# One pipeline for an attention tail and the state space entry behind it

### What is the reference?

```python
alpha = ee / (denom[dst] + 1e-16)                 # softmax over the edges of a node
agg = segment_sum(h[src]*alpha, dst) + b_gat
scores = layernorm(agg).reshape(M, HEADS, 4).mean(1)
w = softmax(top_k(scores, 2))                     # gates of the 4 experts, two of them zero
out = sum over e of g[e] * (gelu(x@W1[e]+b1[e])@W2[e]+b2[e])    # + x, the residual
...
n1 = layernorm(x, 1e-6); n2 = layernorm(n1, 1e-5)*ln_w + ln_b    # entry: xs
dt = softplus(n2 @ W_dt + dt_bias)
```

### What was edited?

The entry becomes a class `Entry` whose stages run inside the first tail's tile loop, on tiles that the tail has just finished and that are still in SBUF; the second tail runs the same loop without them. Stage j of the entry works on tile k-2-j at step k. The blend is shared: ScalarE makes scaled copies of two experts' blocks, VectorE blends the other two, TensorE adds all three. Both work on tile k+1 at step k. A gate group is 32 blocks; its work is cut in pieces at `yield`, done at steps 2, 4, 5, 6 and 7 of eight. SP issues loads ahead of the stores of earlier tiles, and the stores of `xs` and `dt` move from GpSimd's queue to SP's. A norm keeps its logarithm in the tile of the squares. PSUM banks and some SBUF tiles of the tail's set-up are used again by the entry.

```diff
@@ Norm.__init__
-        self.log=room.sb(name+"_log",[P,2,T])
+        self.log=self.sq
@@
-GROUP=64
+GROUP=32
@@ class Entry (new; its stages are those of mamba_in)
+        self.n1=Norm(...,lambda i,par:x[:,par,:],lambda e,i,par: e.wait_ge(added,i+1),...)
+        def free(e,i,par):
+            if i>=2: e.wait_ge(self.xs_put[par],i//2*16)
+            self.stepped.before(e,i,2)
+    def step(self,t,stages,order):
+        for j in order:
+            i=t-2-j
+            if 0<=i<TILES: stages[j](i,i%2)
+    def store(self,sp,i):
+        if i<0: return
+        self.affine.of(sp,i)
+        sp.dma_start(self.xs_out[:,at:at+T],self.xs[:,i%2,:]).then_inc(self.xs_put[i%2],16)
+        self.softened.of(sp,i)
+        sp.dma_start(self.dt_out[:,i*T:(i+1)*T],self.dt[:,i%2,:]).then_inc(self.dt_put[i%2],16)
...
@@ attention, second block, SyncE
                 def load(t):
                     if t>=AHEAD:
-                        sp.wait_ge(blended,(t-AHEAD+1)*BLOCKS*EX)
-                        sp.wait_ge(mixed,t-AHEAD+1)
+                        sp.wait_ge(gated,(t-AHEAD+1)*BLOCKS)
+                        sp.wait_ge(blended,(t-AHEAD+1)*BLOCKS*2)
+                def load_x(t):
+                    if t>=AHEAD: sp.wait_ge(mixed,t-AHEAD+1)
-                for t in range(TILES):
-                    sp.wait_ge(added,t+1)
-                    sp.dma_start(x_out[:,t*T:(t+1)*T],xo[:,t%2,:]).then_inc(x_put[t%2],16)
+                for t in range(TILES+2):
                     if t+AHEAD<TILES: load(t+AHEAD)
+                    if 0<=t-1 and t-1+AHEAD<TILES: load_x(t-1+AHEAD)
+                    if 0<=t-2: store(t-2)
+                    if m: m.store(sp,t-7)
@@ TensorE
+                        pe.wait_ge(gated,t*BLOCKS+q+1)
+                        for e in range(2): nc.tensor.matmul(mixP[t%2][:,q*P:q*P+P],pair[:,t%2,q,e,:],ident[:,:],start=False,stop=False,skip_group_check=True)
+                        pe.wait_ge(blended,(t*2+1)*BLOCKS+q+1)
                         last=nc.tensor.matmul(mixP[t%2][:,q*P:q*P+P],part[:,t%2,q,:],ident[:,:],start=False,stop=True,skip_group_check=True)
+                for k in range(TILES+AFTER):
+                    if m: m.step(k,m_stages,(3,1,2,0,4))
+                    if k<TILES: mix(k)
@@ ScalarE
+                def gate(t):
+                    act.wait_ge(g_ready,t//GT+1)
+                    act.wait_ge(y_in[t%AHEAD],(t//AHEAD+1)*16)
+                    if t>=2: act.wait_ge(mixed,t-1)
+                    for q in range(BLOCKS):
+                        j=t*BLOCKS+q
+                        for e in range(2):
+                            last=nc.scalar.activation(pair[:,t%2,q,e,:],yin[:,t%AHEAD,q,e*P:e*P+P],ACT.Copy,scale=gt[:,e,j:j+1])
+                        last.then_inc(gated,1)
+                for k in range(-1,TILES+AFTER):
+                    if 0<=k<=LAST and k%GT==3: part_of_group=group()
+                    if 0<=k<=LAST and k%GT in (3,5,7): next(part_of_group,None)
+                    if 0<=k-1<TILES: leave(k-1)
+                    if m: m.step(k,m_stages,(3,1,4))
+                    if k+1<TILES: gate(k+1)
+                    if m: m.step(k,m_stages,(2,0))
@@ VectorE
-                    for e in range(EX):
+                    for e in range(2,EX):
...
+                for k in range(-1,TILES+AFTER):
+                    if 0<=k<=LAST and k%GT==2: part_of_group=group(k//GT+1)
+                    if 0<=k<=LAST and k%GT in (2,4,5,6,7): next(part_of_group,None)
+                    if m: m.step(k,m_stages,(2,0,3,1))
+                    if k+1<TILES: blend(k+1)
+                    if m: m.step(k,m_stages,(4,))
...
-        mamba_in(nc,x2,a["lnw"],a["lnb"],a["wdt"],a["dtb"],a["c_ones"],xs,dt)
```

More of the change, by code:

```diff
@@ L1072, in attention @@
+def attention(nc, keep, src, dst, ad, table, rows_d, state_d, bgat, gamma, beta, eye, x, xn, w1, b1, w2, b2, ffn, x_out, beside=None, entry=None, tag="g"):
     with ExitStack() as ctx0:
@@ L1246, in attention @@
             joins=r.sb("joins",[NF,4,P])
-            row=r.sb("row",[NF,10,P])
+            rows10=r.sb("row",[NDT,10,P])
+            row=rows10[0:NF,:,:]
             flag=r.sb("flag",[1,P])
@@ L1277, in attention @@
             gt=r.sb("g",[P,4,HI])
[L1278 to L1281, removed]
+            bank=[r.pb(f"bank{k}",[P,T]) for k in range(5)]
+            rowsP=bank[0][0:NF,:].rearrange("p (a b) -> p a b",b=P)
+            topsP=bank[1][0:NF,0:P]
+            colP=bank[2][:,0:64].rearrange("p (a b) -> p a b",b=32)
+            movedP=[bank[3+k][:,:].rearrange("p (a b) -> p a b",b=HI) for k in range(2)]
             AHEAD=3
@@ L1285, in attention @@
             part=r.sb("part",[P,2,BLOCKS,P])
+            pair=r.sb("pair",[P,2,BLOCKS,2,P])
             xo=r.sb("xo",[P,2,T])
@@ L1290, in attention @@
             x_put=r.pair("x_put")
[L1291 removed]
+            gated,blended,mixed,added=r.sem("gated"),r.sem("blended"),r.sem("mixed"),r.sem("added")
+            g_ready=r.sem("g_ready")
             p_in=r.sem("p_in")
@@ L1303, in attention @@
             a_done=r.sem("a_done")
+            rooted=r.sem("rooted")
             GT=GROUP//BLOCKS
-            def tiles(body, group):
-                group(0)
-                for t in range(TILES):
-                    if t%GT==GT//4 and t//GT+1<HI//GROUP: group(t//GT+1)
-                    body(t)
+            AFTER=7 if entry else 1
+            LAST=TILES-GT-1
+            m=Entry(nc,r,bank,moving[:,:,:,:].rearrange("p a b c -> p a (b c)"),rows10[:,0:8,:].rearrange("p (a b) c -> p a (b c)",a=2),xo,added,entry) if entry else None
             MOVES=(NR+1)//2
@@ L1353, in _, with mix @@
                     nc.tensor.matmul(movedP[k%2][:,:,:],to_row[:,:],moving[:,k%2,:,:],start=True,stop=True).then_inc(moved,1)
-                for t in range(TILES):
+                if m: m.tensor_start(pe)
+                def mix(t):
                     if t>=2: pe.wait_ge(added,t-1)
@@ L1370, in _, with group @@
                 go(row[:,5:7,:],row[:,5:7,:],ACT.Exp)
-                def group(q):
+                def group():
                     go(x3[:,:,:,:],x3[:,:,:,:],ACT.Exp)
-                    go(one[:,:],one[:,:],ACT.Ln,bias=eps[:,0:1])
+                    yield
+                    act.wait_ge(a_go,turn[0]+1)
+                    nc.scalar.activation(one[:,:],one[:,:],ACT.Ln,bias=eps[:,0:1]).then_inc(rooted,1)
+                    roots[0]+=1
+                    act.wait_ge(rooted,roots[0])
                     go(one[:,:],one[:,:],ACT.Exp,scale=-0.5)
+                    yield
                     go(ex[:,:,:],ex[:,:,:],ACT.Exp)
+                def gate(t):
[7 more added lines that the diff above has]
+                        last.then_inc(gated,1)
                 def leave(t):
@@ L1378, in leave @@
                     if t>=2: act.wait_ge(x_put[t%2],t//2*16)
+                    if m: m.n1.centred.before(act,t,2)
                     nc.scalar.copy(xo[:,t%2,:],mixP[t%2][:,:]).then_inc(added,1)
-                tiles(leave,group)
+                m_stages=m.scalar(act) if m else None
+                if m: m.scalar_start(act)
+                for _ in group(): pass
+                for k in range(-1,TILES+AFTER):
[5 more added lines that the diff above has]
+                    if m: m.step(k,m_stages,(2,0))
             @block.vector
@@ new lines, in _ @@
+                m_stages=m.vector(dve) if m else None
+                if m: m.vector_start(dve)
+                for _ in group(0): pass
+                for k in range(-1,TILES+AFTER):
[4 more added lines that the diff above has]
+                    if m: m.step(k,m_stages,(4,))
```

257 lines of the change are left out of this document (127 added, 130 removed).

### What did one profiled run look like?

How to read it: one execution, slowest core, us unless ns; L and a number is a source line. 1 busy time by engine, 2 the same in 40 slices (tenths; PEclk the granted TensorE clock), 3 DMA queues, 4 the chain that set the end, 5 groups by cost and what they waited for, 6 DMA issues and landing times. The chain is left out here.

```text
span 17694.7 us, 238235 instructions
## 1 busy us (share of the span) xinstructions
PE 7275.7 (41%) x86506; PEld 3912.4 (22%) x86506; DVE 7922.3 (45%) x12617; ACT 4414.1 (25%) x7103; POOL 9481.4 (54%) x10003
## 2 busy tenths in 40 slices
PE   0179711145221222136799999872112211222114
PEld 0123311023110111012355555331111111111012
DVE  9978576643111111175688888531111111111128
ACT  0123233322110011005665566641001110111000
POOL 0012477777777777660110000157777777777764
PEclk9589855577665666568899999986556655666556
DMA  1011221143222222244211111443222222222226
GB/s 47 0 50 44 72 52 21 20 114 113 61 61 55 54 61 62 57 156 131 60 49 48 46 48 49 154 119 65 58 55 58 61 58 55 58 61 61 53 55 224
DMA packets 949454, 1207.72 MB, mean 68 GB/s; under 512 B 371956, under 2 KB 587092, under 8 KB 929236
## 3 DMA queue, kind: packets, MB, share of 16 engines
q1 hardware_dynamic: 394036, 571.90, 9.9%
q0 software_dynamic: 328768, 179.97, 7.4%
q10 hardware_dynamic: 225888, 444.68, 7.4%
HBM read 672.45 MB, written 523.25 MB: 68 GB/s over the span
## 5 line engine op out<-in xcount | busy, mean ns | idle before, releaser
L1005 POOL DMA_INDIRECT g_got<-table,g_ring x8192 | 7740.1, 945 | 2520.4 <-issue 2490.9
L1203 DVE TENSOR_TENSOR g_z<-g_gs,g_wide 128x512 f32<-128x512 f32 x64 | 44.0, 688 | 5364.3 <-DMA g_gs<-rows 5364.3
L1046 PE MATMUL g_ffn<-g_xn,g_w 128*128 128x512 f32 x1024 | 556.9, 688 | 3967.1 <-ACT g_hid L1060 3940.4
L1046 PE MATMUL g0s_turn<-g_xn,g_w 128*128 128x512 f32 x1024 | 554.3, 685 | 2670.4 <-ACT g0s_ei L1060 2669.1
L1159 ACT ACTIVATE g_wide<-g_z 128x512 f32<-128x512 f32 x64 | 38.5, 601 | 6083.4 <-DVE g_z L1203 6083.4
L571 POOL DMA_INDIRECT m2b_got<-dst,k_blki x256 | 243.3, 950 | 2185.2 <-DVE m2b_le L583 2108.4
L1046 PEld LDWEIGHTS g_ffn<-g_xn,g_w 128*128 128x128 f32 x1024 | 190.4, 215 | 4287.6 <-ACT g_hid L1060 4193.6
L1046 PEld LDWEIGHTS g0s_turn<-g_xn,g_w 128*128 128x128 f32 x1024 | 189.7, 214 | 2988.8 <-ACT g0s_ei L1060 2921.7
L1338 POOL DMA_INDIRECT g_tot<-state,k_last_row x512 | 598.5, 1169 | 156.1 <-issue 156.1
L571 POOL DMA_INDIRECT cb_got<-dst,k_blki x256 | 250.6, 979 | 725.4 <-DVE cb_le L583 662.4
L951 POOL DMA_INDIRECT ad<-h_hs,k_start_row x512 | 504.5, 985 | 242.9 <-issue 147.7
(11 more groups left out here) (438 smaller groups left out, 19170.3 us busy)
## 6 DMA issues: line engine op xcount, KB each, us to landing
g_got<-table,g_ring POOLq DMA_INDIRECT x8192
ffn<-g_y ACTq DMA_DIRECT2D x128, 1024.0 KB
g_yin<-ffn SPq DMA_DIRECT2D x128, 1024.0 KB
rows<-g_got SPq DMA_DIRECT2D x512, 192.0 KB
g_gs<-rows ACTq DMA_DIRECT2D x64, 1536.0 KB, 6.4
state<-g_out ACTq DMA_DIRECT2D x64, 1536.0 KB, 5.5
h_x<-x SPq DMA_DIRECT2D x128, 256.0 KB
xn<-h_xn ACTq DMA_DIRECT2D x128, 256.0 KB
```

Source lines behind the costliest of these rows:

```text
L1005: pool.indirect_dma_start(self.got[:,par,k,:],None,self.table,bass.IndirectOffsetOnAxis(ap=self.ring[:,par,k:k+1].bitcast(u32),axis=0)).th ...
L1046: TE.matmul(self.hP[:,f,:],self.w1[:,e,f*P:f*P+P],self.xs[:,par,:],start=True,stop=True).then_inc(self.up,1)
```

### How long did it take before?

| | |
|---|---|
| median of three runs | 17695.13 us |
| the profiled execution, its own time | 17696.22 us |
| its span, first to last instruction | 17694.7 us |
| mean granted clock of TensorE | 0.709 of full |
| busy: PE, DVE, ACT, POOL | 41%, 45%, 25%, 54% of the span |
| moved by DMA | 1207.72 MB, mean 68 GB/s |

### What was expected?

Stages laid end to end bound the kernel though their loads fall on different units; overlapped, a loop of waits through the entry's store would set the step. 17696 - 236 (first layer) - 89 (second tail) = 17371 us, range 17310 to 17430.

### Did it help?

The edit saved 1.8% of the run time.

The changed kernel takes **17380.9 us** (median of 4 runs, 17351.1 to 17428.4) against 17697.6 for the kernel before (4 runs beside them): ratio 0.9823, 95% interval 0.9809 to 0.9836. 17371 was predicted. The profiled execution, at 17428.4 us, is the longest of the four; part of that lies in code that the change doesn't touch, so I compare stages.

The account below looks back on a forecast made before the run.

Parts of the forecast that it names:

- The start: First layer's tail: 32 fetches fewer before group 0, its gates begun at 7554.7 instead of 7594.7 and ready at 7579.7.
- The loop: First layer's joint stretch: block load, entry's xs store behind it, VectorE's scale and blend, next load; 11.4 us a step.
- the landing: Part of the first layer's joint step: 7.5 us from the block load's issue until the entry's store has landed.
- the long step of a group: First layer, one step in eight: the long gate piece, 11 us, overhangs VectorE's free time by 6 us, six times.
- draining: End of the first layer's joint stretch: seven steps of 5 us each, 35 us, last store issued at 8361.
- The gate pieces: VectorE's gates, 25 us a group of 32 blocks: the wait covers the first two pieces but one; the long one overhangs.
- ScalarE's copies: Joint step's blend: eight scaled 128x128 copies at 0.33 us each, 2.6 us in all, range 2.0 to 5.1.
- The second tail: Last stage of the kernel: fetches set the pace at 50 us per eight tiles; 89 us gained (60 to 159).
- No loop: Rival, chance 0.20: in the joint stretch the store lands early, ScalarE sets 9.7 us a step; total 17288.
- Loops add up: Rival, chance 0.22: joint steps take 13.5 us as delays add; 116 us gained there, 60 in the second tail; total 17520.
- TensorE at half clock: Rival, chance 0.05: TensorE at 1.2 GHz binds the joint step at 17.7 us; total 17859, slower than before.
- the pieces pay with nothing: Rival, chance 0.03: gates stay whole on the path, joint steps as long as both stages; within 50 us of 17696.

Follow-up runs that it names:

- order (10.28): Changed kernel with the entry's xs store issued ahead of the block load on SyncE: 17248.6 us, 0.9734 of the kernel before.
- room (the same 140 us): Changed kernel with three xs buffers instead of two, order of stores and loads unchanged: 17249.6 us, 0.9735 of the kernel before.
- 2.1 us more VectorE work (14.55): Changed kernel with the whole blend on VectorE, without ScalarE's scaled copies and their eight matmuls: 17573.4 us, 0.9913 of the kernel before.
- 1.28 more (13.72): Changed kernel with VectorE doing the entry's two scalings ahead of its two centrings: 17429.1 us, 0.9828 of the kernel before.

### Why was the prediction right, and where it was not?

**The start was right.** Group 0 at 7554.90 (7554.7 predicted), the first blend at 7579.28 (7579.7), the next wait for fetches until 7596.75 (7599), the first xs store at 7641.7 (7640).

**The loop was right, its length 1.0 us short.** It runs through the places named, and the steps of four runs bear it out from four sides: order (10.28), room (the same 140 us), 2.1 us more VectorE work (14.55), 1.28 more (13.72). The term mis-sized is the landing: 7.5 us were taken from a load's 5.2 and 0.75 for each 256 KiB behind it, and 8.7 were measured. By the last semaphore updates (medians of 39 steps) the load landed 6.6 us after its issue and the three transfers behind it 0.7 us apart, so it is the load that was taken too short. The 5.2 came from taking 0.75 off a measured 5.95 for the store ahead; in the kernel before, the tail's first block load (issued at 7513.93), with no store ahead, had itself taken 6.15.

**Three errors nearly cancel, and one is left.** The loop has 53 intervals, not 57, since the last block load stands ahead of the store of tile 53; each is 1.0 us longer; and the long step of a group is 3.5 us over the others where 6 were taken. Together they took 684 us (686 predicted). What was left out is the end: ten intervals of draining took 80 us, not seven of 5, since there the entry runs alone, at about the 7.8 us a tile that the prediction had read for it. Hence the last store at 8408 instead of 8361. Ten microseconds came back in the gap behind it, which I had left as it was, and 11 in the second tail: the changed stages together took 26 us more than predicted in the profiled execution. That the median of the total lies within 10 us of the forecast is in part luck.

**The gate pieces fit as said.** All but the long one hide in VectorE's wait, as steps of the common length show; whole, a group makes its step 31.0 - 12.57 = 18.4 us longer.

**ScalarE's copies.** Eight take 2.43 us, 0.30 each (0.33 taken from bounds of 0.25 and 0.64).

**The second tail was right by its size and wrong by its reason.** The step that failed reads: "No entry here; each step has less than 5 us on each engine and so the fetches set the pace". The same loop of a store behind a load, which I had found for xs, lies here with xo over two tiles, and gives 6.15 us a tile (50/8 = 6.25 predicted, by coincidence). The last fetch was issued 336 us after the first; the fetches were stretched by 17 us (259.4 + 78.0 - 320) rather than 57, and the end came 123 us behind the last, beyond the 100 that the prediction had named as a sign of being wrong. With both stores ahead (422 us) the end comes 82 us behind the last fetch, at 340: only then is the tail near the pace that the prediction had assumed.

**The rivals.** "No loop" needed the store to land early; it didn't. "Loops add up" (13.5 us) lies 1.1 us from the step that came, as far as the forecast does on the other side, and its gain of 60 for the second tail was too low. TensorE at half clock did not come: 0.88 of the full clock was granted in the joint stretch. That the pieces pay with nothing is refuted by the run with whole gates.

**The rules cited.** The Trainium skill (DMA: Bandwidth & Descriptors, "Queues, rings and completion order") has the descriptors of one ring taken in order; I took that for the cause of the late store. In the changed kernel a step's transfers do land in the order of their issue, 6.6, 7.2, 7.9 and 8.6 us after the load's. But the store lands just as late behind a load on another queue (8.64 against 8.69 us), so order in one ring was not needed for it. The same section says that an engine takes turns between the queues that have work, a whole packet of descriptors at a time. The load of x on the second queue did pass the block load, the stores did not; how many such packets a transfer is the traces do not tell, so whether that rule holds here stays open.

On the fetches the prediction took one rule from the Trainium skill (SBUF — State Buffer, "Who interferes with whom"), that on tensor_scalar, and so made 60 us of gain the lower end. The same section also has an instruction with two SBUF inputs contend with a GpSimd instruction that reads SBUF, and the fused operations have two. The fetches' stretch fell with the fused operations, which the change cut from twelve to four a tile; that it goes by these ports no run shows.

### What carries over to other kernels?

When a store is issued behind a large load, and the store's buffer is what the next step of the chain overwrites, the load's whole transfer stands in the step: put the store ahead in the order of issue, or give it one more buffer (140 us here by either). Moving the load to another queue did not help here, since it was still issued first. A loop found once should be looked for at every double buffer on that queue, also where another limit seems to bind. An engine's share of busy time becomes the limit only once the loop is cut: here ScalarE's 70% of the window became 92%.

### What did the hardware show that I had not expected?

- A 256 KiB store issued 0.8 us after a 1 MiB load on another queue holds up the next writer of its buffer as long as one behind the load on the same queue: until 8.64 and 8.69 us after the load's issue. A 256 KiB load issued on that other queue at the same moment as the 1 MiB one landed ahead of it (3.2 against 7.7 us).
- 512 more of VectorE's fused operations (scalar_tensor_tensor, two inputs in SBUF, 128x128) came with 56 us more of GpSimd's indirect fetches beside them, 512 more tensor_scalar with 15; each is one profiled execution, and the first changed other engines' work too.
- A DMA on ScalarE's queue was issued at 8010.03, though eight scaled copies that stand ahead of it in the program ran from 8010.25 to 8012.68: the issue did not wait for the arithmetic before it. So it went in 50 of 54 steps of that run.
